# A second product made in row layout: its bias as a product of ones, and relu with the residual in one VectorE operation

## What was changed

The second product takes a tile of relu'd columns as weights and W2T as the moving operand, so that its result comes in rows. Its bias is put into the bank first by a product of a row of ones and a broadcast row. W2T and the bias are halved once, ahead of the pipeline, so that VectorE makes relu(h)/2 + x in one operation straight from PSUM, half of what was made before; the layernorm's epsilon of that half of the columns is quartered, which splits one small operation of the variance into two. ScalarE's relu of the second product and TensorE's transposes back are gone. Two PSUM banks serve the product in turn.

```diff
+        half_b2 = zero_row[0:1, 0:D]
+        fed2 = [pm2, pT2]
...
             def step2(q):                      # TensorE
-                if q.sum is not None:
-                    k = q.sum
-                    pe.wait_ge(c_relu, k + 1)
-                    ge(pe, c_y, k)
-                    transposes(pT2, lambda r: f(rl2[k % 2])[:, r * P:(r + 1) * P]).then_inc(c_back, 1)
...
                 if q.second is not None:
                     k = q.second
                     pe.wait_ge(c_r, k + 1)
-                    ge(pe, c_relu, k)
-                    pe.matmul(pm2[:], W2T[:], f(r2b[k % 2]), start=True, stop=True).then_inc(c_mm2, 1)
+                    ge(pe, c_y, k - 1)
+                    fed = fed2[k % 2]
+                    pe.matmul(fed[:], ones[0:1, :], half_b2.unsqueeze(1).to_broadcast([1, R, D]), start=True, stop=True)
+                    for r in range(R):
+                        mm = pe.matmul(fed[:, r * D:(r + 1) * D], r2b[k % 2][:, r, :], W2T[:], start=False, stop=True,
+                                       skip_group_check=True)
+                    mm.then_inc(c_mm2, 1)
...
                                                # ScalarE
-                if q.second is not None:
-                    k = q.second
-                    act.wait_ge(c_mm2, k + 1)
-                    ge(act, c_back, k - 1)
-                    A.activation(f(rl2[k % 2]), pm2[:], ACT.Relu, bias=col["L2b2"]).then_inc(c_relu, 1)
...
                                                # VectorE, ahead of the pipeline
+            V.tensor_scalar(W2T[:], W2T[:], 0.5, None, ALU.mult).then_inc(c_skip, 1)
+            dve.wait_ge(bns["pe"], 3)
+            V.tensor_scalar(half_b2, pm3[1][0:1, 0:D], 0.5, None, ALU.mult).then_inc(c_skip, 1)
...
                 if q.sum is not None:
-                    dve.wait_ge(c_back, k + 1)
+                    dve.wait_ge(c_mm2, k + 1)
                     ge(dve, c_xc, k - 1)
-                    V.scalar_tensor_tensor(out=y2[k % 2], in0=rows, scalar=2.0, in1=pT2[:].rearrange("p (r d) -> p r d", r=R),
-                                           op0=ALU.mult, op1=ALU.add).then_inc(c_y, 1)
+                    V.scalar_tensor_tensor(out=y2[k % 2], in0=fed2[k % 2][:].rearrange("p (r d) -> p r d", r=R), scalar=0.0,
+                                           in1=rows, op0=ALU.max, op1=ALU.add).then_inc(c_y, 1)
...
-                    V.scalar_tensor_tensor(out=ch_m[:, 0:8], in0=st[:, b, 0:8, 2], scalar=128.0 * LN_EPS, in1=st[:, b, 0:8, 5],
-                                           op0=ALU.add, op1=ALU.add).then_inc(c_var, 1)
+                    for half, eps in ((slice(0, 4), LN_EPS / 4), (slice(4, 8), LN_EPS)):
+                        V.scalar_tensor_tensor(out=ch_m[:, half], in0=st[:, b, half, 2], scalar=128.0 * eps, in1=st[:, b, half, 5],
+                                               op0=ALU.add, op1=ALU.add).then_inc(c_var, 1)
```

More of the change, by code:

```diff
@@ L236, in build @@
         xin6 = [xin[:, 0], xin[:, 1], at[:, 0], at[:, 1], gr[:, 0], gr[:, 1]]
-        xT2, r2b, rl2, y2 = ([w[n][:] for n in pair_of] for pair_of in
-                             (("h", "xh1"), ("r", "xh2"), ("ms", "ma"), ("x1", "msg")))
+        xT2, r2b, y2 = ([w[n][:] for n in pair_of] for pair_of in
+                        (("h", "xh1"), ("r", "xh2"), ("x1", "msg")))
+        fed2 = [pm2, pT2]
         xC3, cT2 = [oA[:, 0], oA[:, 1], w["xb"][:]], [w["n2"][:], w["xc"][:]]
@@ L396, in build @@
         c_turned, c_xt, c_mm1, c_r, c_mm2 = sem("c_turned"), sem("c_xt"), sem("c_mm1"), sem("c_r"), sem("c_mm2")
-        c_relu, c_back, c_y, c_st1 = sem("c_relu"), sem("c_back"), sem("c_y"), sem("c_st1")
+        c_y, c_st1 = sem("c_y"), sem("c_st1")
         c_xc, c_t3, c_ct, c_mm3 = sem("c_xc"), sem("c_t3"), sem("c_ct"), sem("c_mm3")
@@ L716, in step2 @@
                     i = q.batch
-                    pool.wait_ge(c_var, 5 * (i + 1))
+                    pool.wait_ge(c_var, 6 * (i + 1))
                     ge(pool, c_xc, min(i - 1, K2))
@@ L905, in _ @@
             pe.matmul(pm3[0][:, 0:1], covE[:, 0:D], ones[:, 0:1], start=True, stop=True).then_inc(bns["pe"], 1)
+            pe.matmul(pm3[1][0:1, 0:D], col["L2b2"], ident[:], start=True, stop=True).then_inc(bns["pe"], 1)
             pe.wait_ge(c_ready, 1)
             def step2(q):
-                if q.sum is not None:
-                    k = q.sum
-                    pe.wait_ge(c_relu, k + 1)
-                    ge(pe, c_y, k)
-                    transposes(pT2, lambda r: f(rl2[k % 2])[:, r * P:(r + 1) * P]).then_inc(c_back, 1)
                 if q.skip is not None:
@@ L1504, in _ @@
             V.tensor_tensor(Ws[:], Ws[:], ident[:], ALU.add).then_inc(c_skip, 1)
-            dve.wait_ge(c_skip, 2)
+            V.tensor_scalar(W2T[:], W2T[:], 0.5, None, ALU.mult).then_inc(c_skip, 1)
+            dve.wait_ge(bns["pe"], 3)
+            V.tensor_scalar(half_b2, pm3[1][0:1, 0:D], 0.5, None, ALU.mult).then_inc(c_skip, 1)
+            dve.wait_ge(c_skip, 4)
             dve.wait_ge(bns["ready"], BN_DONE)
@@ L1556, in step2 @@
                     V.tensor_tensor(ch_d[:, 0:8], st[:, b, 0:8, 1], st[:, b, 0:8, 4], ALU.subtract).then_inc(c_var, 1)
-                    V.scalar_tensor_tensor(out=ch_m[:, 0:8], in0=st[:, b, 0:8, 2], scalar=128.0 * LN_EPS, in1=st[:, b, 0:8, 5],
-                                           op0=ALU.add, op1=ALU.add).then_inc(c_var, 1)
-                    dve.wait_ge(c_var, 5 * i + 1)
+                    for half, eps in ((slice(0, 4), LN_EPS / 4), (slice(4, 8), LN_EPS)):
+                        V.scalar_tensor_tensor(out=ch_m[:, half], in0=st[:, b, half, 2], scalar=128.0 * eps, in1=st[:, b, half, 5],
+                                               op0=ALU.add, op1=ALU.add).then_inc(c_var, 1)
+                    dve.wait_ge(c_var, 6 * i + 1)
                     V.scalar_tensor_tensor(out=ch_q[:, 0:8], in0=ch_d[:, 0:8], scalar=0.25, in1=ch_d[:, 0:8],
@@ L1562, in step2 @@
                     V.tensor_tensor(ch_s[:, 0:8], st[:, b, 0:8, 1], st[:, b, 0:8, 4], ALU.add).then_inc(c_var, 1)
-                    dve.wait_ge(c_var, 5 * i + 3)
+                    dve.wait_ge(c_var, 6 * i + 4)
                     ge(dve, c_pow, i)
```

## The program it belongs to

```python
def _L2_gnn_ref(x, edge_index, eps, W1, b1, gamma, beta, W2, b2):
    src, dst = (edge_index[0], edge_index[1])
    agg = jax.ops.segment_sum(x[src], dst, num_segments=n)
    h = (1.0 + eps) * x + agg
    h = h @ W1.T + b1
    mean = jnp.mean(h, axis=0)
    var = jnp.mean(jnp.square(h - mean), axis=0)
    h = (h - mean) * jax.lax.rsqrt(var + BN_EPS) * gamma + beta
    h = jax.nn.relu(h)
    h = h @ W2.T + b2
    return x + jax.nn.relu(h)
...
x = _layernorm(x + _L2_gnn_ref(...), axis=-1)
x = _layernorm(x + _L3_gnn_ref(...), axis=-1)   # for nodes without an edge: x @ Wskip + bskip
```

## Where the time went without the edit

| what | value |
|---|---|
| time, median of 3 runs (lowest to highest) | 3283.99 us (3281.41 to 3286.24) |
| the profiled execution's own time, its span | 3284.01 us, 3282.3 us |
| busy over the whole span | PE 77%, PEld 55%, DVE 69%, ACT 55%, POOL 71% |
| 2500 to 2600 us, node groups of the second pipeline: busy | PE 82.38, DVE 86.24, ACT 76.17, POOL 68.11 us of 100; granted clock 1.00 |
| 2262 to 2330 us, edge groups: busy | PE 34.66, DVE 49.45, ACT 22.21, POOL 25.43 us of 68; granted clock 0.71 |
| POOL pow, L572, 128x8, 2400 to 2800 us | 76 times, 1654 ns each |
| ACT relu with the bias, L1152 | 687 ns each |
| PE transposes back, L767 of w_ms | 0.60 us for four |
| DVE sum, L1515, from PSUM | 684 ns each |
| DVE small operation of the variance, L1557 | 167 ns each, begun 0.09 to 0.12 us apart |

### Profiler output for the unedited kernel

One profiled execution on the slowest core, in us unless ns is written; L12 is line 12 of the kernel. 1 busy time (PEld: TensorE's weight loads), 2 busy tenths in 40 slices (PEclk: granted clock), 3 DMA queues, 4 the chain that ended last, 5 costly groups with the idle time before them and its releaser, 6 DMA issues. The chain is left out here.

```text
span 3282.3 us, 51846 instructions
## 1 busy us (share of the span) xinstructions
PE 2543.6 (77%) x12938; PEld 1804.0 (55%) x12938; DVE 2251.1 (69%) x8544; ACT 1809.7 (55%) x3822; POOL 2324.2 (71%) x2019
## 2 busy tenths in 40 slices
PE   3999999999999999755647765555588888867784
PEld 2767676766666666455536653333255555534442
DVE  3777777777777777554468871114788888858886
ACT  2787878777777777600034442223377777743331
POOL 6999999899999678856677767773356653237775
PEclk9999999999999999877655556667799999978876
DMA  2322232211212110034345541112445544411110
GB/s 68 86 86 86 81 88 81 62 62 61 65 57 65 36 30 26 19 53 52 46 131 179 179 149 48 46 47 62 140 159 176 172 163 151 142 49 31 35 37 26
DMA packets 218965, 273.43 MB, mean 83 GB/s; under 512 B 54656, under 2 KB 115219, under 8 KB 218749
## 3 DMA queue, kind: packets, MB, share of 16 engines
q1 hardware_dynamic: 169149, 214.50, 20.9%
q0 software_dynamic: 49600, 56.44, 7.8%
HBM read 137.89 MB, written 135.78 MB: 83 GB/s over the span
## 5 line engine op out<-in xcount | busy, mean ns | idle before, releaser
L572 POOL TENSOR_TENSOR rn<-chv,mhalf 128x4 f32<-128x4 f32 (+1 forms) x379 | 636.6, 1686 | 372.5 <-DVE chv L1565 316.2
L834 PE MATMUL pm<-Wf,gT 128*128 128x128 f32 x3936 | 459.5, 275 | 0.0
L834 PEld LDWEIGHTS pm<-Wf,gT 128*128 128x128 f32 x3936 | 451.3, 192 | 12.9 <-issue 12.9
L802 PE MATMUL pm3a<-w_n,Wf 128*128 128x512 f32 x492 | 266.4, 623 | 22.7 <-ACT gT L1006 21.4
L802 PE MATMUL pm3b<-w_n,Wf 128*128 128x512 f32 x492 | 251.2, 592 | 0.0
L866 PE MATMUL pm<-X,gT 128*128 (+1 forms) x800 | 142.4, 360 | 121.7 <-DVE gT L1392 121.7
L677 POOL DMA_INDIRECT table_y<-oA,sums_at x100 | 164.2, 1642 | 96.5 <-issue 49.2
L1010 ACT ACTIVATE oB<-ub,ynm 128x128 f32<-128x128 f32 x492 | 227.3, 489 | 6.4 <-DVE ynm L1374 6.4
L866 PEld LDWEIGHTS pm<-X,gT 128*128 128x128 f32 x800 | 137.9, 273 | 126.2 <-issue 126.2
L1080 ACT ACTIVATE w_n<-pT,cols 128x512 f32<-128x512 f32 x123 | 95.7, 778 | 197.7 <-PE pT L767 197.7
L767 PE MATMUL pT<-ident,w_xh 128*128 128x128 f32 x984 | 159.0, 285 | 58.2 <-ACT w_h L1175 18.9
(11 more groups left out here) (298 smaller groups left out, 7087.1 us busy)
## 6 DMA issues: line engine op xcount, KB each, us to landing
table_y<-oB SPq DMA_DIRECT2D x98, 256.0 KB, 2.0
table_b<-oA SPq DMA_DIRECT2D x97, 256.0 KB, 2.3
xin<-in_x_dram SPq DMA_DIRECT2D x66, 256.0 KB, 2.7
table_c<-oA SPq DMA_DIRECT2D x65, 256.0 KB, 2.1
out_dram<-s2b SPq DMA_DIRECT2D x65, 256.0 KB, 2.0
xin<-table_y SPq DMA_DIRECT2D x50, 256.0 KB, 2.6
at<-table_y SPq DMA_DIRECT2D x48, 256.0 KB, 2.6
xin<-table_b SPq DMA_DIRECT2D x34, 256.0 KB, 2.8
```

Of the source, the lines that this page charges most:

```text
L572: return POOL.tensor_tensor(out, in_, mhalf[:, 0:in_.shape[-1]], ALU.pow)
L802: pe.matmul(pm3[c % 2][:], Wf1[:, c * P:(c + 1) * P], f(w["n2"][:]), start=True, stop=True).then_inc(mm3_done, 1)
L834: mm = pe.matmul(pm4[:, r * D:(r + 1) * D], gT[:, c, r * P:(r + 1) * P], Wf2[:, c, :], start=(c == 0 and r == 0), stop=(c == 3), skip_grou ...
```

## Expected

The prediction took TensorE's order to bound the node steps at 5.64 us: 0.32 us more a step, 31 us over 98, plus 2.5 us in edge steps. 3284 + 34 = 3318, put at 3316 us for partial steps, range 3299 to 3333.

## Measured

Slower: a run takes 1.5% more time than it did.

| | before | after |
|---|---|---|
| time, median (lowest to highest) | 3284.08 us (3281.41 to 3286.24), 4 runs | 3333.06 us (3326.3 to 3334.92), 4 runs |
| ratio, with its 95% interval | | 1.0146 (1.0128 to 1.0163) |
| span of the profiled execution | 3282.3 us | 3333.1 us |
| node groups of the second pipeline, mean of 93 steps | 5.319 us | 5.758 us |
| edge groups, one step | 4.46 us | 4.48 us |

The account below looks back on a forecast made before the run.

Parts of the forecast that it names:

- the removed work: Node steps: 0.69 us of ScalarE relu and 0.60 us of TensorE transposes, claimed to lie outside the loop closing the step.
- TensorE's order: Node step: TensorE's sequence from pG through skip, first and second products to turn, claimed to close later than VectorE's, at 5.64 us.
- VectorE's loop: Node step: loop of VectorE and GpSimd, 5.32 us before, claimed to become 5.42 us with one more small operation.
- TensorE's wait of 0.67 us for the normalised rows: Node step before the change: TensorE is ahead of VectorE and waits 0.67 us for the normalised rows.
- TensorE's round: One node step on TensorE: 1.33 (pG to skip) + 1.00 (skip) + 0.86 (first) + 0.95 + 1.00 (second) + 0.50 (turn) = 5.64 us.
- the first product ahead of it: TensorE's first product in the node step, ahead of the bias product, counted at 0.86 us.
- turn: Last term of TensorE's order in a node step, after the second product, counted at 0.50 us.
- 31 us on 98: Node steps of the second pipeline: 0.32 us more a step, 31 us over 98 steps.
- The extra small operation on VectorE: VectorE, between statistics and pow: one more small operation, claimed to add 0.09 to 0.12 us a step.
- The 2.5 us expected from the 25 edge groups: Edge steps: TensorE has time to spare, so the 25 steps pay only the small operation, 2.5 us.

## Afterwards

### Why the prediction was right about the direction, and 17 us short

**The main cause.** The change puts a bias product, a row of ones times the halved bias, between TensorE's first product and the four products of the second one (the row products). It lies in TensorE's fixed order, and that order now sets the length of a node step: 5.76 us, where before a loop of VectorE and GpSimd set it at 5.32 us. With the bias product left out and all else of the change kept, the kernel took 3289.5 us in place of 3333.1 us. With all its products kept, but the bias product issued earlier, where TensorE waits for ScalarE's copy of the transposed normalised rows anyway, it took 3294.1 us. At its place, most of the cost is the product's shape: made from 128 rows (127 of them zero) there, it left the kernel at 3293.5 us.

**That the removed work gave nothing back** was right. The prediction said that the 0.69 us of relu on ScalarE and the 0.60 us of transposes back on TensorE lay in holes, so that taking them away would not shorten the step. With an equal relu and equal transposes put back as idle work, the step stayed at 5.77 us and the kernel took 3328.5 us, no slower than without them. And where only the bias product was left out and the removed work stayed away, the step was 5.35 us, no shorter than the 5.32 us before the change.

**That TensorE's order would close the step in place of VectorE's loop** was right: TensorE's wait of 0.67 us for the normalised rows vanished, and VectorE now waits 0.96 us a step for TensorE.

**The size of TensorE's order** was where the prediction failed. It added up TensorE's round in one node step, from the start of one operation to the start of the next, as 5.64 us; it measured 5.76 us. The terms that were mis-sized are the bias product, put at 0.95 us from start to start, which took 1.05, and the first product ahead of it, kept at 0.86 us, which now takes 0.96. The transposes of the next rows (turn) came out at 0.44 in place of 0.50 us. In these traces the weights of the one-row product weren't loaded ahead while the product of 128 rows before it ran, nor were those of the next full product while the one-row product ran: both loads show 0.76 us of idle time before them, where full shapes show 0.24. With the bias made from 128 rows, the first product, the bias and the row products took 0.86, 0.86 and 0.89 us in place of 0.96, 1.05 and 0.99, which is 0.39 us a step. The prediction took a one-row product's shown length, 1.12 us, from the third pipeline and shortened it to 0.95 us as if the loads around it still overlapped. The trace of the kernel before had both sizes at that same place, with the two late loads:

```profile
3000.98 1.02 PE L973 MATMUL pm<-w_h,Wk 128*128 128x512 f32 x2
...
3001.93 0.29 PEld L946 LDWEIGHTS pm<-bsr,ones 1*128 1x128 f32 x2 [0.76 <-issue]
...
3001.93 1.12 PE L946 MATMUL pm<-bsr,ones 1*128 1x512 f32 x2
...
3002.98 0.97 PEld L948 LDWEIGHTS pm<-Wskip,w_n 128*128 128x128 f32 x8 [0.76 <-issue]
```

From start to start the product ahead took 0.95 us and the one-row product 1.05 us. With these two the sum would have been 5.83 us, and 5.77 us with the 0.44 us of turn. Over 93 full node steps the loss was 40.8 us; the prediction had put 31 us on 98.

The Trainium skill, page "TensorE: Matmul & The Clock Gate", section "Step-by-step: what each phase is for", says that a weight load is pulled ahead of running products when the row groups don't conflict or when it goes to the background buffer, and that the number of rows doesn't matter to a load's time. The trace agrees on the load's own time (0.29 us for the two loads of one row, 0.30 us for two of 128 rows) and shows that the pulling ahead was lost for the one-row product and its successor. Why it was lost, no run here shows.

**The extra small operation on VectorE** (the change splits one operation of the variance into two) was put at 0.09 to 0.12 us a step and cost about 0.03: the two halves take 0.15 us to the start of the next operation where the one took 0.12, and the edge steps, which VectorE's loop still closes, went from 4.46 to 4.48 us. The 2.5 us expected from the 25 edge groups were about 0.65 us by the step (25 x 0.026).

**What the prediction didn't have** is TensorE's clock, which goes with some 7.5 of the 50.8 us between the two profiles. In the edge steps the granted clock stayed at 0.50 (1.2 GHz), where it had been 0.68 to 0.76, and the edge groups and the filling with node groups took 5.6 us more. About 2 of these are the slower steps themselves (0.65 us of the small operation and some three node steps of 0.44 us); the other 3.6 us are put down to the first node steps at half the clock, which is read from the traces and was not tried by itself. At the start of the third pipeline the lower level lasted longer, which cost 3.9 us.

The low clock was there without the one-row product too. With the bias product left out the edge clock was 0.50 in the same 35 us window, though the edge groups and the filling then took only 125.5 us (124.3 before, 130.0 after the change): the lower level by itself did not cost that stretch its time. With the 128-row bias the clock was 0.85 and the stretch 125.5 us, and with the removed relu and transposes put back 0.68 and 126.1 us. The start of the third pipeline, 12.4 us before and 16.3 us after, took 15.3 us without a bias product and 15.2 us with the 128-row one, but 12.9 us with the one-row product issued earlier and 12.6 us with the removed work put back. Each of these readings is from one profile, and the four executions of the changed kernel lie up to 8.6 us apart (3326.3 to 3334.92 us), so that parts of this size can be in part chance; what sets them stays open.

All in all the forecast was 3316 us in a range of 3299 to 3333, and the kernel took 3333.06 us, at the very top of it and 0.06 us beyond.

### What to carry to other kernels

Work that is taken off an engine gives time only if the engine is what comes last there; look at what fills its waits first, and then at where in its fixed order the replacement stands. Before a bias is put in by a one-row product between full-height products, price what it does to its neighbours too, and look for a place in the trace where such a product already stands. Here the product padded with zeros to 128 rows was 40 us cheaper, and the one-row product moved to where TensorE waits for ScalarE was 39 us cheaper. When one engine's loop is close behind the one that sets the step (here 0.67 us of wait), sum its whole order from start to start before adding to it.

### What the runs showed of the hardware

- A product of one row with one row, 512 columns in float32, took 1.05 us from start to start between full-height products, and the product ahead of it and the four behind it took 0.10 us more, the four together; the same columns with 128 rows took 0.86 us. Its 128 times fewer rows made it dearer, not cheaper.
- TensorE's shown busy time doesn't say which level the clock is at. At the edge groups one-row products with the row products kept it busy for 35.00 of 35 us and the granted clock was 0.50; with the bias of 128 rows it was busy for 18.71 us and the clock was 0.85; with the one-row product and four more transposes a step it was 32.27 us and 0.68. With no bias product at all it was 15.98 us and 0.50. Each is one profile, and what sets the clock is left open.
- Splitting an operation of eight columns into two of four on VectorE cost 0.03 us, not an operation's length.
